# A two-block Macaron stack on one Trainium2 core: the L1 expert loops take their router sigmoid from silu and tanh, and their norm root from Newton steps on VectorE

**Profile.** One profiled execution on the slowest core, in us unless ns is written; L12 is line 12 of the kernel. 1 busy time (PEld: TensorE's weight loads), 2 busy tenths in 40 slices (PEclk: granted clock), 3 DMA queues, 4 the chain that ended last, 5 costly groups with the idle time before them and its releaser, 6 DMA issues. The chain is left out here.

```text
span 1899.5 us, 23602 instructions
## 1 busy us (share of the span) xinstructions
PE 1251.9 (66%) x6114; PEld 931.6 (49%) x6177; DVE 1259.0 (66%) x4089; ACT 720.0 (38%) x1409; POOL 843.2 (44%) x843
## 2 busy tenths in 40 slices
PE   3149769999999949946989989710001000799998
PEld 3138637677667637835767664400001000576766
DVE  6325466766776644536787767489999997466765
ACT  2137534444444416635655645400000000355554
POOL 2754580322221134547776540045555553255554
PEclk9999968999998969978899999855555555699999
DMA  9123210000000003310000005900001002000000
GB/s 329 50 64 106 83 37 3 23 19 18 16 19 11 12 22 95 101 50 23 16 17 13 1 1 121 167 0 1 1 1 45 1 1 45 0 6 12 6 11 12
DMA packets 85250, 73.98 MB, mean 39 GB/s; under 512 B 18111, under 2 KB 78915, under 8 KB 83588
## 3 DMA queue, kind: packets, MB, share of 16 engines
q1 hardware_dynamic: 76932, 55.80, 11.6%
q0 software_dynamic: 8192, 16.79, 3.0%
HBM read 37.43 MB, written 35.13 MB: 38 GB/s over the span
## 5 line engine op out<-in xcount | busy, mean ns | idle before, releaser
L346 POOL TENSOR_TENSOR s_h_low<-s_hf,s_h_high 128x512 fp32r<-128x512 f32 (+1 forms) x288 | 352.9, 1230 | 332.0 <-ACT s_h_high L342 331.2
L1860 POOL DMA_INDIRECT slots_in<-s_queries,s_to_slot x128 | 126.7, 990 | 370.7 <-DVE s_to_slot L1810 334.3
L342 ACT CAST s_h_high<-s_hf 128x512 fp32r<-128x512 f32 (+1 forms) x288 | 170.3, 591 | 42.7 <-DVE s_hf L489 23.2
L560 ACT ACTIVATE s_ga<-bank 128x512 f32<-128x512 f32 x192 | 115.0, 600 | 179.1 <-PE bank L622 178.8
L1013 ACT ACTIVATE s_scratch<-bank,s_negm 128x128 f32<-128x128 f32 (+1 forms) x320 | 108.4, 409 | 161.7 <-DVE s_negm L1099 161.0
L620 PE MATMUL bank<-s_x_high,s_m_high 128*128 128x512 f32 x384 | 162.5, 423 | 0.0
L621 PE MATMUL bank<-s_x_low,s_m_high 128*128 128x512 f32 x384 | 157.1, 409 | 0.0
L622 PE MATMUL bank<-s_x_high,s_m_low 128*128 128x512 f32 x384 | 156.5, 408 | 0.0
L1375 PE MATMUL bank<-s_wo,s_scratch 128*128 128x128 f32 x64 | 11.8, 369 | 206.4 <-DMA s_scratch<-by_channel_o 206.4
L890 PE MATMUL bank<-s_scratch 128*128 128x512 f32 x224 | 133.3, 680 | 0.9 <-ACT s_scratch L994 0.9
L1642 POOL TENSOR_TENSOR s_qS<-s_m_memory,s_scratch 128x2048 f32<-128x2048 f32 x16 | 64.9, 4056 | 151.4 <-DVE s_m_memory L1570 151.4
(11 more groups left out here) (285 smaller groups left out, 3450.9 us busy)
## 6 DMA issues: line engine op xcount, KB each, us to landing
s_qS<-slots_in SPq DMA_DIRECT2D x32, 256.0 KB, 3.1
slots_out<-s_ab_s SPq DMA_DIRECT2D x32, 256.0 KB, 2.4
slots_in<-s_hf SPq DMA_DIRECT2D x5, 1024.0 KB, 8.1
s_m_weights<-m_weights SPq DMA_DIRECT2D x3, 1024.0 KB, 15.1
s_m_weights<-m_weights SPq DMA_DIRECT2D x1, 2304.0 KB
s_x<-x SPq DMA_DIRECT2D x4, 512.0 KB, 6.2
slots_in<-s_queries,s_to_slot POOLq DMA_INDIRECT x128, 2.2
s_qS<-slots_in SPq DMA_DIRECT2D x16, 128.0 KB, 2.3
```

What stands on the lines that cost most here:

```text
L342: return copy(high, whole)
L346: return eng.tensor_tensor(low, whole, high.bitcast(F32), ALU.subtract)
L560: nc.scalar.activation(ga[:, j % 2, :], A[j % 2][:], mix.func).then_inc(q.ga_ready, 1)
L1860: nc.gpsimd.indirect_dma_start(slots_in, bass.IndirectOffsetOnAxis(to_slot[:, t, k:k + 1], 0), xn_ring[:, m, t % TPC, :], None).then_inc(q ...
```

**Timings so far.**

| | before |
|---|---|
| median of 3 runs | 1907.32 us (1904.11 to 1910.42) |
| the profiled execution | 1901.29 us, span 1899.5 us |
| granted TensorE clock, mean of the span | 0.828 |
| busy: PE / DVE / ACT / POOL | 1251.9 / 1259.0 / 720.0 / 843.2 us |
| first mix stage | about 845 to 1135 us of the span |
| second mix stage | about 1635 us to the end |
| table loads in the mix stages | L537 x16, L560 x22, L246 most of 18, 1283 ns each |

**Reference program.**

```python
def _layernorm(x, axis=-1, eps=1e-05):
    m = jnp.mean(x, axis=axis, keepdims=True)
    v = jnp.var(x, axis=axis, keepdims=True)
    return (x - m) / jnp.sqrt(v + eps)

def _L1_ffn_ref(x, w12, w3, shared_w1, shared_w2, shared_w3, router_w, expert_bias):
    xf = x.reshape(-1, d)
    shared = jax.nn.silu(xf @ shared_w1.T) * (xf @ shared_w2.T) @ shared_w3.T
    scores = jax.nn.sigmoid(xf @ router_w.T)
    _, top_idx = jax.lax.top_k(scores + expert_bias, TOP_K)       # 2 of 8
    mask = jax.nn.one_hot(top_idx, N_EXPERTS, dtype=xf.dtype).sum(axis=-2)
    gates = scores * mask
    h12 = jnp.einsum('td,ehd->teh', xf, w12)
    h1, h2 = jnp.split(h12, 2, axis=-1)
    h = jax.nn.silu(h1) * h2 * gates[:, :, None]
    routed = jnp.einsum('teh,edh->td', h, w3)
    return (shared + routed).reshape(b, s, d)

    x = x + 0.5 * _L0_ffn_ref(_layernorm(x, axis=-1), ...)
    x = x + _L0_attn_ref(_layernorm(x, axis=-1), ...)
    x = x + 0.5 * _L0_ffn_ref(_layernorm(x, axis=-1), ...)
    x = x + 0.5 * _L1_ffn_ref(_layernorm(x, axis=-1), ...)
    x = x + _L1_attn_ref(_layernorm(x, axis=-1), ...)
    x = x + 0.5 * _L1_ffn_ref(_layernorm(x, axis=-1), ...)
```

**Change tried.** In the mix stages the sigmoid of the router is computed as tanh and silu, with a reciprocal and two multiplications on VectorE: sigmoid(z) = silu(z)/z below -1, held at -1 above, times a tanh factor. The square root in the first mix stage becomes a start value from the bits and two Newton steps on VectorE, in two parts of five and four instructions. The normalization of a chunk and the copy of the transposed gates move from VectorE to ScalarE. The steps are spread anew over the blocks, and the transposition of the gates moves from block 11 to block 0 of the next chunk.

```diff
+        def chunk_root(v, nm, parts, step):
...
+            y, var_ = at(rstd), at(var)
...
+            if step == 0:
+                v.wait_ge(nm.var_ready, nm.vector_parts + 1)
+                link(1, nc.vector.tensor_scalar(y.bitcast(U32), var_.bitcast(U32), -0.5, ROOT_BITS, ALU.mult, ALU.add))
+                link(2, nc.vector.tensor_tensor(square, y, y, ALU.mult))
+                link(3, nc.vector.scalar_tensor_tensor(out=square, in0=square, scalar=-ROOT_A, in1=var_, op0=ALU.mult, op1=ALU.mult))
+                link(4, nc.vector.scalar_tensor_tensor(out=y, in0=square, scalar=ROOT_A * ROOT_B, in1=y, op0=ALU.add, op1=ALU.mult))
+            else:
...
+                link(5, nc.vector.tensor_tensor(square, y, y, ALU.mult))
+                link(6, nc.vector.scalar_tensor_tensor(out=square, in0=square, scalar=-0.5, in1=var_, op0=ALU.mult, op1=ALU.mult))
+                nc.vector.scalar_tensor_tensor(out=y, in0=square, scalar=1.5, in1=y, op0=ALU.add, op1=ALU.mult).then_inc(nm.ready, 1)
+                v.wait_ge(nm.ready, 2 * part + 1)
+                nc.vector.scalar_tensor_tensor(out=at(shift), in0=at(shift), scalar=-0.5, in1=y, op0=ALU.mult, op1=ALU.mult).then_inc(nm.ready, 1)
...
+        def normalize_scalar(act, nm, m):
+            act.wait_ge(nm.ready, 2 * nm.scalar_parts)
+            for j in range(TPC):
+                t = m * TPC + j
+                ins = nc.scalar.activation(
+                    xn4[:, j, :], x[:, bass.ds(t, 1), :].rearrange("p a d -> p (a d)"), ACT.Identity,
+                    bias=shift[:, bass.ds(t, 1), :].rearrange("p a b -> p (a b)"),
+                    scale=rstd[:, bass.ds(t, 1), :].rearrange("p a b -> p (a b)"))
...
-        PREP = ("norm", "key", "first", "key2", "second", "gates", "split", "gatesT")
+        PREP = ("z", "score", "key", "first", "key2", "second", "gates", "split")
...
-            if step == "norm":
+            if step == "z":
...
+                v.wait_ge(q.logits_ready, m + 1)
+                nc.vector.tensor_scalar(r["zc"][:], logits, -1.0, None, ALU.min)
+                nc.vector.tensor_scalar(r["zm"][:], logits, -1.0, 0.5, ALU.max, ALU.mult).then_inc(q.z_ready, 1)
+                v.wait_ge(q.z_ready, m + 1)
+                links.link(nc.vector.reciprocal(r["rz"][:], r["zc"][:]))
+            elif step == "score":
+                v.wait_ge(q.score_ready, m + 1)
+                links.link(nc.vector.scalar_tensor_tensor(out=r["rz"][:], in0=r["s1"][:], scalar=0.5 / SIGMOID_AT_MINUS_ONE, in1=r["rz"][:],
+                                                          op0=ALU.mult, op1=ALU.mult))
+                links.link(nc.vector.scalar_tensor_tensor(out=r["score"][:], in0=r["th"][:], scalar=1.0, in1=r["rz"][:], op0=ALU.add, op1=ALU.mult))
...
-        HOOKS = ((9, 10, 10, 11, 11, None), (1, 2, 3, 4, 5, 7))
+        HOOKS = ((8, 9, 10, 11, None, None), (0, 1, 2, 3, 5, 6))
...
-            steps = {0: "norm", 4: "key", 5: "first", 7: "key2", 8: "second", 9: "gates", 10: "split", 11: "gatesT"}
+            steps = {3: ("z",), 7: ("score", "key"), 8: ("first",), 9: ("key2",), 10: ("second", "gates"), 11: ("split",)}
...
-                    if j == 6 and not first:
-                        next_stats(n - 1)
+                    if j in (8, 9) and not first:
+                        next_stats(n - 1, (2 * (j - 8), 2 * (j - 8) + 2))
...
-                    act.wait_ge(q.logits_ready, m + 1)
-
-                    wait_for(act, q.g24_ready, m)
-                    nc.scalar.activation(r["score"][:], M[:, 0:TPC * E].rearrange("p (t e) -> p t e", e=E), ACT.Sigmoid).then_inc(q.score_ready, 1)
-
-            steps = {1: "xf", 3: "score"}
+                    act.wait_ge(q.z_ready, m + 1)
+                    nc.scalar.activation(r["s1"][:], r["zc"][:], ACT.Silu)
+                    nc.scalar.activation(r["th"][:], r["zm"][:], ACT.Tanh).then_inc(q.score_ready, 1)
+
+            steps = {0: "norm", 1: "xf", 4: "score"}
...
+                    if j == 1:
+                        prep("gatesT", n, par)
...
-            steps = {1: "xT", 2: "logits", 11: "gT"}
+            steps = {1: "xT", 2: "logits"}
...
+                    if j == 0 and not first:
+                        prep("gT", n, par)
```

More of the change, by code:

```diff
@@ L6 @@
+import math
 from contextlib import ExitStack
@@ L147, in build @@
         xn4 = sb("xn4", [P, TPC, D])
+        root_tmp = sb("root_tmp", [P, 2 * TPC, 1])
         xTs = sb("xTs", [P, CHUNK])
@@ L171, in __init__ @@
                 self.ready = sem("norm_ready")
+                self.root_links = sem("norm_root_links")
+                self.root_parts = 0
         def tile_stats(t):
@@ L196, in norm_vector @@
                                            op1=ALU.add).then_inc(nm.var_ready, 1)
-            v.wait_ge(nm.std_ready, part + 1)
+            v.wait_ge(nm.std_ready, part + 1 - nm.root_parts)
             nc.vector.reciprocal(rstd[:, at], rstd[:, at]).then_inc(nm.ready, 1)
@@ L241, in chunk_norm_end, with link, chunk_root_scalar @@
             v.wait_ge(nm.ready, 2 * part + 2)
+        ROOTED = ('mix',)
+        ROOT_BITS, ROOT_A, ROOT_B = float(0x5F1FFFF9), 0.703952253, 2.38924456
+        def chunk_root(v, nm, parts, step):
+            at = lambda a: picked(a, parts)
+            base = 6 * nm.root_parts
+            def link(k, ins):
+                ins.then_inc(nm.root_links, 1)
+                v.wait_ge(nm.root_links, base + k)
+            y, var_ = at(rstd), at(var)
+            square = root_tmp[:, 0:TPC] if len(parts) == 1 else root_tmp[:].rearrange("p (c t) k -> p c t k", c=2)
+            if step == 0:
[5 more added lines that the diff above has]
+            else:
+                part, nm.vector_parts = nm.vector_parts, nm.vector_parts + 1
+                nm.root_parts += 1
+                link(5, nc.vector.tensor_tensor(square, y, y, ALU.mult))
[3 more added lines that the diff above has]
+                nc.vector.scalar_tensor_tensor(out=at(shift), in0=at(shift), scalar=-0.5, in1=y, op0=ALU.mult, op1=ALU.mult).then_inc(nm.ready, 1)
+                v.wait_ge(nm.ready, 2 * part + 2)
+        def chunk_root_scalar(act, nm):
+            nm.scalar_parts += 1
         def chunk_norm_scalar(act, nm, parts):
@@ L272, in normalize @@
                     shift[:, bass.ds(t, 1), :].rearrange("p a b -> p (a b)"), ALU.mult, ALU.add)
+            return ins
+        def normalize_scalar(act, nm, m):
[6 more added lines that the diff above has]
+                    scale=rstd[:, bass.ds(t, 1), :].rearrange("p a b -> p (a b)"))
             return ins
@@ L320, in build @@
         gT = sb("gT", [P, 2, CHUNK], BF16)
-        r = {n: sb("r_" + n, [P, TPC, E]) for n in ("key", "eq", "c", "oh1", "oh2", "key2", "g", "t", "score", "r1", "r2")}
+        r = {n: sb("r_" + n, [P, TPC, E]) for n in ("key", "eq", "c", "oh1", "oh2", "key2", "g", "t", "score", "r1", "r2", "zc", "zm", "rz", "s1", "th")}
         r1s = {n: sb("rs_" + n, [P, TPC, 1]) for n in ("m1", "m2", "i1", "i2")}
@@ L369, in __init__ @@
                 self.logits_ready = stage_sem(s, "logits_ready")
+                self.z_ready = stage_sem(s, "z_ready")
                 self.score_ready = stage_sem(s, "score_ready")
@@ L374, in __init__ @@
                 self.links = stage_sem(s, "links")
-        PREP = ("norm", "key", "first", "key2", "second", "gates", "split", "gatesT")
-        LINKS = 12
+        PREP = ("z", "score", "key", "first", "key2", "second", "gates", "split")
+        LINKS = 15
+        SIGMOID_AT_MINUS_ONE = 1.0 / (1.0 + math.e)
         def prep_vector(v, s, mix, q, links, step, m, n0, par):
             bc = lambda a: a[:].broadcast_to([P, TPC, E])
-            if step == "norm":
+            if step == "z":
                 links.at(m)
-                if not (isinstance(m, int) and m == n0 and has_head(s)):
-                    wait_for(v, q.xT_ready, m)
-                    normalize(m - n0).then_inc(q.xn_ready, 1)
+                logits = M[:, 0:TPC * E].rearrange("p (t e) -> p t e", e=E)
+                v.wait_ge(q.logits_ready, m + 1)
[8 more added lines that the diff above has]
+                links.link(nc.vector.scalar_tensor_tensor(out=r["score"][:], in0=r["th"][:], scalar=1.0, in1=r["rz"][:], op0=ALU.add, op1=ALU.mult))
             elif step == "key":
                 key = r["key"]
-                v.wait_ge(q.score_ready, m + 1)
                 links.link(nc.vector.tensor_tensor(key[:], r["score"][:], route_bias[:], ALU.add))
@@ L421, in prep_vector @@
                 nc.vector.tensor_copy(g24_b[:, :, 2 * E:3 * E], r["r2"][:]).then_inc(q.g24_ready, 1)
-            elif step == "gatesT":
-                v.wait_ge(q.gT_ready, 2 * m + 1)
-                nc.vector.tensor_scalar(gT[0:32, par, :], M[0:32, :], 1.0, None, ALU.mult).then_inc(q.gT_ready, 1)
         def split_link(v, q, m, k, ins):
@@ L465, in residual, with next_stats @@
                 ins.then_inc(x_done[s + 1], 1)
-            def next_stats(n):
```

(51 more changed lines are left out.)

**After the run.** New time over old: 1.0088, so slower.

The kernel takes 1920.32 us (1916.62 to 1921.69, 5 runs) where the kernel before, run beside it, takes 1904.11 us (1897.09 to 1910.42): the ratio is 1.0088, with a 95% interval of 1.0068 to 1.0109. It is slower, by 16.2 us or 0.9%. The profiled execution has a span of 1916.1 us against 1899.5.

The account below looks back on a forecast made before the run. TensorE was taken to bound the mix stages, with table loads breaking its flow. First-stage savings of 19.5, 3 and 4 us plus 10.5 us in the second made 37 us, about 1.9%: 1870 us, range 1852 to 1888.

Parts of the forecast that it names:

- TensorE bounds the mix stages: Both mix stages: TensorE is the bound, its own work in a chunk being 29.9 us, while ScalarE's table loads break its flow.
- forecast floor of 29.9: Mix stages: TensorE's own work in a chunk, 32.25/34.00 of the second stage's 31.5 us, taken as the least chunk time.
- even for VectorE, as forecast: VectorE, mix stages: about a dozen short steps gained, normalization and gate copy given away, put at even.
- Silu, tanh and the moved work leave ScalarE without loads and with room: ScalarE, mix stages: it loses 5.1 us of loads, takes some 2 us of work and has room.
- the rival named in the prediction: Mix stages: tanh doesn't share silu's table, only the root's ten loads go, 1912 us; chance of slower 0.04.
- The loads cost TensorE 1.5 us in a chunk of the second stage: Second mix stage: two table loads of 1.28 us delay silu and VectorE's product; saving 1.5 us in seven chunks, 10.5 us.
- The 2.49 us gap before 952.62 us: First mix stage: TensorE stands 2.49 us at a gate row because table loads delay silu, then VectorE's product.
- VectorE at 90% of a chunk, with 0.6 us for small waits and 0.1 in the second stage: First stage: VectorE busy for 90% of a 30 us chunk, 0.6 us left for small waits; second stage 0.1 us.
- The clock: After TensorE's gate-row wait the first stage shows a granted clock of 0.95, the second 1.00; the floor uses second-stage figures.
- The first stage: forecast 26.5 us less: First mix stage: five chunks with norm 34.4 to 30.5 us, 19.5 us; last two 3 us; first chunk and prologue 4 us.

**Why the prediction was wrong.**

The main cause of the slowdown is contention between VectorE and GpSimd. The change packs VectorE's short router steps and the layer norm's statistics closely into blocks 7 to 11 of each chunk; VectorE falls behind by some tenths of a us, and its next short step starts just after GpSimd's split (the 1.29 us subtraction that gives the low part of a block), which holds it until the split ends. With the split made to read almost nothing, in both kernels, the changed kernel took 1858.65 us and the other 1879.11; with the full split it took 1920.32 against 1904.11. With the split complete, and only the short steps and statistics of the second stage spread thinner, the changed kernel took 1884.15, and no short step was held (none took over 0.5 us) in six of that stage's eight chunks. In the same six chunks 22 steps, 28.2 us together, were held in the changed kernel, against 6 with 5.6 us before the change, and the six chunks took 24.3 us longer. The page "SBUF — State Buffer" of the Trainium skill (Who interferes with whom) says that a VectorE instruction with two SBUF inputs contends with a GpSimd instruction that reads SBUF, and in its Summary that the second one to issue blocks fully until the first finishes. The trace agrees: 0.19 us became 1.32.

- **TensorE bounds the mix stages: right.** With the short steps spread out, it was busy for all of the 175.35 us of those six chunks, 29.2 us a chunk, a little below the forecast floor of 29.9. The moved work was even for VectorE, as forecast: without the reading split it was busy for 116.4 us in those chunks after the change and 118.4 before.
- **Silu, tanh and the moved work leave ScalarE without loads and with room: right.** No load stood between silu and tanh, so the rival named in the prediction, that tanh would need its own table, didn't happen. The time ended on its side, slower, by another way.
- **The loads cost TensorE 1.5 us in a chunk of the second stage: too large.** With the sigmoid replaced by tanh and nothing else changed, the kernel before took 1892.36 us against 1898.51, and a chunk of the second stage 0.7 us less. That price is net of VectorE's holds, which grew from 5.6 to 8.0 us in six chunks. The 2.49 us gap before 952.62 us, on which the prediction leaned, had no load directly before it. Silu's result had been ready for 4.1 us; the product waited for VectorE's own short steps before it, one of which (L394, 0.19 us elsewhere) took 1.67 us:

```profile
947.18 0.60 ACT L560 ACTIVATE s_ga<-bank 128x512 f32<-128x512 f32 x1
...
948.80 0.96 POOL L1872 DMA_INDIRECT s_qS<-slots_out,s_of_slot  x1
...
949.00 0.18 DVE L392 TENSOR_TENSOR s_r_key<-s_r_score,s_route_bias 128x32 f32<-128x32 f32 x1
...
949.45 1.67 DVE L394 TENSOR_TENSOR s_r_eq<-s_r_key,s_rs_m 128x32 f32<-128x32 f32 x1
...
949.76 1.28 POOL L346 TENSOR_TENSOR s_h_low<-s_hf,s_h_high 128x512 fp32r<-128x512 f32 x1
...
951.87 0.69 DVE L455 TENSOR_TENSOR s_gg<-s_ga,bank 128x512 f32<-128x512 f32 x1
```

A load had its share only earlier: VectorE was busy without a break from 946.88 us on, after 1.46 us of waiting for silu behind a load. L394 ends with the split but starts 0.31 us before it, inside GpSimd's indirect DMA, in which L392 isn't held. Why is open; without the reading split, and with the indirect DMAs in place, L394 wasn't held in the four chunks.

- **VectorE at 90% of a chunk, with 0.6 us for small waits and 0.1 in the second stage: this is the step that failed.** It added up durations and took VectorE's share as its only limit. In the second stage VectorE was busy for 66% of the time, before and after the change, and still made TensorE wait 28.1 us in six chunks (10.4 before); the sum allowed 0.1 us a chunk. What counts is when a short step starts against GpSimd's split. The six chunks became 24.3 us longer instead of 9 shorter.
- **The clock.** The floor of 29.9 us is read from a stretch at a granted clock of 1.00, so the sum took that clock for the first stage too, where it was 0.93 in the four chunks before the change and 0.95 after. In the second stage it fell from 1.00 to 0.96: 25 matmuls ran at 1.2 GHz, in four bouts, at 0.63 us instead of 0.40. Each bout began during TensorE's 2.55 us wait for the gates or within 1.6 us of its end; the two waits of 1.50 us at the same place had none. That is an effect of the collisions, since the wait is 2.55 us only where the last cast of the gates (L480) is held; without the reading split the clock was 1.00 in both stages.
- **The first stage: forecast 26.5 us less, measured 0.4 less.** Five chunks went from 172.2 to 171.5 us. The table loads went, but VectorE's holds grew from about 13 to about 21 us in four of the chunks, and TensorE's waits from 11.6 to 17.8 us; with the reading split gone these four took 117.2 us instead of 142.1. The last two, without gathers and norm, saved 1.8 us of the 3 forecast, and the start lost 2.1 where 4 less was forecast.
- **Not forecast:** from the last out copy of the first mix stage to the first of the second the change saved 7.7 us, and 8.9 without the reading split. By the traces 5.7 of the 7.7 us lie between the second stage's first product and its first gate row. Its parts weren't tried one by one.

What stays open is the first stage itself: its steps were never spread on their own there, so that its 25 us are put down to the collisions by the run without the reading split alone, which also makes GpSimd's step shorter (0.20 and 0.52 us in place of 1.29). The same edit in the kernel before bounds what that is worth: 12.6 us in the same four chunks, held steps of its own among them.

**What to carry to other kernels.**

Before short VectorE steps are packed together, look at what GpSimd runs beside them: here a 0.2 us step with two inputs in SBUF that started inside a 1.3 us GpSimd step lasted until that step's end, up to 1.3 us, and which steps start there depends on how late VectorE already is. In a block like this one, three or fewer behind the large product, and five in the last block alone, met no hold in six chunks, with the statistics beside them or not; let them end before GpSimd's step begins. In a profile, sort an engine's small instructions by duration: a maximum many times the median, ending with an instruction of another engine, tells more than the engine's busy share.

**What the runs showed of the hardware.**

- The hold depends on the inputs. Steps with two SBUF inputs (L458, L463, L471) and a cast from SBUF to SBUF (L480, 1.24 us) were held; products of 128x512 with one input from PSUM took their usual 0.69 us beside the same split. The cast has one SBUF input; the same page of the Trainium skill and section say that casts can enter a mode that takes the shared ports, which would explain it, but no run here shows the mode. Not every step with one SBUF input was held: a reciprocal of 128x32 (L442) took its usual 0.35 us inside a split.
- With a split of 4 columns (0.20 us) and a memset of 508 (0.52 us) in place of the full split, no step with two SBUF inputs was held in the ten chunks compared, but the cast L480 was in four cases, for about 0.62 us, to the end of the memset.
- Code that is the same can settle in another rhythm: the four first-stage chunks took 142.1 us in the changed kernel and 145.5 in the one whose second stage alone was spread out, with 17 and 23 held steps.
